# Edge stage of a graph layer: sums kept in PSUM and node numbers read from PSUM, so that no VectorE step of the loop has two SBUF inputs

## The chip, the cores and the metric

The kernel runs on one core of a Trainium2 chip. The metric is the device time of one execution in microseconds (us), and the time of a kernel is the median of its runs. The engines are TensorE (PE; its weight loads are shown apart as PEld), VectorE (DVE), ScalarE (ACT), GpSimd (POOL) and SyncE (SP, which here only issues transfers). SBUF is the large on-chip memory, PSUM the small one that TensorE writes its products to, in eight banks.

## What is computed

`x` has 12,500 nodes of 128 features; there are 200,000 edges, sorted by the node `dst` that receives them, with 128 features each. The hidden width is 256.

```python
h = relu(layernorm(x))
rel_inputs = concat([h[src], h[dst], edge_attr])   # 384 wide
rel_effects = relu(rel_inputs @ re_w1 + re_b1) @ re_w2 + re_b2
agg = segment_sum(rel_effects, dst, 12500)
out = x + relu(concat([h, agg]) @ ea_w1 + ea_b1) @ ea_w2 + ea_b2
```

The first layer's input is the sender's row, the receiver's row and the edge's features, each with its own 128 rows of `re_w1`. A second network on the nodes is computed by the reference too, but its result is not used.

## The kernel before

**Node stage.** The nodes are normalised, and a table `P_dram` with one row of 256 numbers for each node (its part of the first layer as a sender, with the bias) is written to DRAM. This takes the first 116 us or so.

**Edge stage.** The edges are cut into 112 groups of 1,792, a group into 14 tiles of 128, worked on as 7 pairs: 784 pairs in all. For one pair the engines do this:

- GpSimd gathers the senders' rows of `P_dram` into the SBUF tile `P_in`, one indirect DMA for each tile (L569): 14 for a group, 1,568 in all. `P_in` has two buffers of one group each; gathers of group g wait until the adds of group g-2 are done (`pre_ok`).
- TensorE transposes the edges' features into `eT_bank` (bank 0 or 1, columns 0 to 255; L1081). ScalarE rounds them to `ehi` (L697), VectorE takes the rest, `elo` (L918). Ten matmuls (L1099 to L1103) add the edge's and the receiver's part in `pre_bank` (bank 2 or 3), the latter with a one-hot matrix `ohT` that ScalarE makes (L667, L707).
- VectorE adds the gathered rows (L897): in, `pre_bank` and `P_in`; out, the SBUF tile `pre` (shown as `area`). ScalarE makes `hhi` = relu(`pre`), rounded (L703); VectorE makes `hlo` = relu(`pre`) - `hhi` (L911), from two SBUF tiles.
- VectorE makes the one-hot `oh` by comparing the SBUF row of node numbers `iota_free` with the SBUF column `col` (L926). TensorE sums over the edges of each node with `oh` into `sums_bank` (L1130, L1131).

SyncE loads for each group the edges' features `e_in` (896 KB), small tables and indices, and adds the group's sums into a window of rows in DRAM: it reads the window's first node into a register (L384, three times for a group), stores the sums (L448), loads the next window when that has landed (L418), loads a finished node tile's sums `S_in` (L424) and stores a finished output (L433).

**Node slots.** From group 17 on, one finished node tile for each group goes through the second layer and the output network; its small steps stand between the pairs on PE, ACT and DVE. TensorE waits for `S_in` at the second pair of a group; VectorE finishes a tile (L885) in the same place, and only then may SyncE store it.

**Order.** Every engine runs its own instructions in the order written; nothing schedules them. The order of VectorE in a step u is: add of pair u-2, `hlo` of pair u-3, `elo` of pair u, `oh` of pair u-2. TensorE in a step u: transposes of pair u+1, the ten matmuls of pair u-1, a node slot, the sums of pair u-3. `pre_bank`, `eT_bank`, `ehi`, `elo`, `oh`, `hhi` and `hlo` all have two buffers. The semaphores are named after what is done: `pre_ps` the ten matmuls, `pre_ok` the add, `hi_ok`, `lo_ok`, `oh_ok`, `sums_ps`.

Of the kernel before, what the change touches and what calls it, by code (L numbers as in the profile page):

```python
# [5 lines left out]
def bass_gnn_preln_layer_kernel(nc, x, src, dst, edge_attr, re_w1, re_b1, re_w2, re_b2,  # L6
# [18 lines left out]
    f32, f32r = mybir.dt.float32, mybir.dt.float32r  # L25
    bf16, i32 = mybir.dt.bfloat16, mybir.dt.int32
    ALU = mybir.AluOpType
# [49 lines left out]
    with ctx:  # L77
# [39 lines left out]
        class Lay:  # L117
# [37 lines left out]
        P_in = late(2, TG, HID)  # L155
        pre = late(2, 2, HID)

# [54 lines left out]
        names = """c2_in w1a_in b1_in weights_in ident0 consts zeroed dst_in first_ok lead_ok local_ok range_ok outside_ok  # L212
            faults_ok flag_ps flag_ok tail_masked row_ok local_st x_pad x_rest_in whi_ok wlo_ok fills
            stat_ok agg_ok std_ok rstd_ok shift_ok h_ok hT_ps hT_ok hT_kept0 hT_kept1 hT_kept2 hT_kept3 x_biased P_ps P_ok P_st0 P_st1 P_st2 P_st3
# [20 lines left out]
        eT_bank, pre_bank, sums_bank = bank[0:2], bank[2:4], bank[4:6]  # L235
        node_bank = bank[6:8]

        P_rows = P_dram.rearrange("(q t p) c -> q p t c", t=QUAD, p=L)
# [73 lines left out]
        with nc.Block() as block:  # L312
# [296 lines left out]
            def _(act):  # L609
# [79 lines left out]
                def edge_step(u):  # L689
# [9 lines left out]
                    if v.within(NU):  # L699
                        act.wait_ge(s.pre_ok, v.i + 1)  # L700
                        if v.least(2):
                            act.wait_ge(s.sums_ps, v.i - 1)
                        nc.scalar.activation(hhi[:, v.k % 2, :, 0:HID], pre[:, v.k % 2, :, :], ACT.Relu).then_inc(s.hi_ok, 1)  # L703
                    if u.within(NU):
# [38 lines left out]
            def _(dve):  # L743
# [144 lines left out]
                def edge_step(u):  # L888
                    v = u.back(2)
                    if v.within(NU):  # L890

                        g, b, at = v.group(PAIRS), v.k % 2, v.k % PAIRS
                        dve.wait_ge(s.pre_ps, v.i + 1)
                        dve.wait_ge(gathered[g.k % 2][at], 32 * g.uses(2))
                        if v.least(2):
                            dve.wait_ge(s.lo_ok, v.i - 1)
                        nc.vector.tensor_tensor(pre[:, b, :, :], pre_bank[b][:, :].rearrange("p (t c) -> p t c", t=2),  # L897
                                                P_in[:, g.k % 2, 2 * at:2 * at + 2, :], ALU.add).then_inc(s.pre_ok, 1)
                    g, at = u.group(PAIRS), u.k % PAIRS
                    if at == 1 and g.back(LAG + 3).within(NTR):  # L900
                        finish_tile(g.back(LAG + 3))
                    if at == 3 and g.back(LAG + 2).within(NTR):
                        take_effects(g.back(LAG + 2))
                    w = u.back(3)
                    if w.within(NU):

                        b = w.k % 2
                        dve.wait_ge(s.hi_ok, w.i + 1)
                        if w.least(2):
                            dve.wait_ge(s.sums_ps, w.i - 1)  # L910
                        nc.vector.scalar_tensor_tensor(hlo[:, b, :, 0:HID], pre[:, b, :, :], 0.0,  # L911
                                                       hhi[:, b, :, 0:HID].bitcast(f32), ALU.max, ALU.subtract).then_inc(s.lo_ok, 1)
                    if u.within(NU):
# [6 lines left out]
                    if v.within(NU):  # L920
                        g, at = v.group(PAIRS), v.k % PAIRS
                        if at == 0:
                            dve.wait_ge(col_sem[g.k % 2], 16 * g.uses(2))
                        if v.least(2):
                            dve.wait_ge(s.sums_ps, v.i - 1)
                        nc.vector.tensor_tensor(oh[:, v.k % 2, :, :], iota_free[:, :].unsqueeze(1).to_broadcast([L, 2, L]),  # L926
                                                col[:, g.k % 2, 2 * at:2 * at + 2].unsqueeze(2).to_broadcast([L, 2, L]),
                                                ALU.is_equal).then_inc(s.oh_ok, 1)
                    g, at = u.group(PAIRS), u.k % PAIRS
                    if at == 4 and g.back(-1).within(NG):  # L930
# [9 lines left out]

                def windowed():
                    q_lo(Step(0))
                    run(dve, NSTEP * PAIRS + 2, edge_step, UNROLL, EDGE_LOOPS)

# [52 lines left out]
            def _(pe):  # L997
# [76 lines left out]
                def transpose_features(u):  # L1074
                    g, at = u.group(PAIRS), u.k % PAIRS
                    if at == 0:
                        pe.wait_ge(e_sem[g.k % 2], 16 * g.uses(2))
                    if u.least(2):
                        pe.wait_ge(s.elo_ok, u.i - 1)
                    for t in range(2):  # L1080
                        mm = nc.tensor.transpose(eT_bank[u.k % 2][:, t * L:(t + 1) * L], e_in[:, g.k % 2, 2 * at + t, :], ident[:, :])  # L1081
                    mm.then_inc(s.eT_ps, 1)

                def edge_step(u):
# [3 lines left out]
                    if v.within(NU):  # L1088
# [5 lines left out]
                        if v.least(2):  # L1094
                            pe.wait_ge(s.pre_ok, v.i - 1)
                        for t in range(2):
# [36 lines left out]

                def windowed():
                    make_Q(Step(0))
                    transpose_features(Step(0))
                    run(pe, NSTEP * PAIRS + 1, edge_step, UNROLL, EDGE_LOOPS)
# [52 lines left out]
```

## Time and profile before

| | us |
|---|---|
| median of 3 runs | 2201.11 (2197.41 to 2202.03) |
| the profiled execution, its span | 2198.8 |
| PE busy | 1901.7 (86%) |
| PEld busy | 1834.9 (83%) |
| DVE busy | 1737.5 (79%) |
| POOL busy | 1613.0 (73%) |
| ACT busy | 1534.3 (70%) |

The profile is one execution; its span is 2.3 us under the median of the runs. Busy time is the union of an engine's instructions; register, branch and semaphore instructions aren't counted as busy. Matmul ends are modelled and consecutive ones overlap, so PE's busy share isn't its peak. Idle time of an engine is put down to what ended it; "issue" means that nothing in the profile was waited for. TensorE's granted clock is shown as a share of full speed.

### The profile page before, as it was taken

The numbers are of one execution on the slowest core, as the hardware profiler recorded it, in microseconds if no ns is written. First come the engines' busy times: TensorE is split into PE (matmuls) and PEld (weight loads), VectorE is DVE, ScalarE is ACT, GpSimd is POOL, SyncE is SP. The second block draws the span as 40 slices with busy tenths as digits, with TensorE's granted clock in tenths as the row PEclk, the third lists the DMA queues.
The fourth block names the chain that finished last, engine by engine and source line by source line (L and its number), as shares of the span: only waits on it lengthen the run. The fifth ranks groups of instructions, "written<-read, shape, count | busy, mean of one in ns | idle before, by whom it ended". The sixth has DMA issues, their size and how long they took to land.

```text
span 2198.8 us, 59224 instructions
## 1 busy us (share of the span) xinstructions
PE 1901.7 (86%) x14932; PEld 1834.9 (83%) x14932; DVE 1737.5 (79%) x3872; ACT 1534.3 (70%) x3792; POOL 1613.0 (73%) x1608
## 2 busy tenths in 40 slices
PE   4768788898998989889889898998889888989997
PEld 3667788798988888889889888988888888888986
DVE  6967777787878888878878788887888778878884
ACT  4656666676777777767767677776777777767774
POOL 3367777777777777777777777777777777777773
PEclk9989999999999999999999999999999999999998
DMA  8777676677776777677777677776677777777773
GB/s 244 261 231 222 203 203 204 205 207 215 206 215 201 206 226 216 195 212 223 208 195 219 206 215 212 213 218 207 208 212 212 211 210 214 213 210 218 209 216 97
DMA packets 257429, 462.80 MB, mean 210 GB/s; under 512 B 72656, under 2 KB 172536, under 8 KB 257384
## 3 DMA queue, kind: packets, MB, share of 16 engines
q1 hardware_dynamic: 181688, 256.34, 37.2%
q0 software_dynamic: 75264, 205.62, 33.9%
q8 instruction: 17, 0.28, 0.1%
q10 hardware_dynamic: 432, 0.33, 0.1%
q14 instruction: 28, 0.23, 0.0%
HBM read 397.39 MB, written 50.83 MB: 204 GB/s over the span
## 4 chain that ended last, share of the span: by engine, by line
PE 35%; SPq 24%; DMA 14%; issue 12%; POOL 8%; DVE 6%; DVEq 0%; ACT 0%; POOLq 0%; ACTq 0%
SPq L384 15%; POOL area L569 8%; DMA sums_dram<-win_out 5%; PE bank L1130 4%; PE bank L1099 4%; PE bank L1102 4%; PE bank L1100 4%; PE bank L1131 4%; PE bank L1103 4%; PE bank L1101 4%; PE bank L1081 4%; DMA S_in<-sums_dram 3%; DMA e_in<-in_edge_attr 3%; DVE hlo L911 1%; DMA area<-P_dram,idx 1%
## 5 line engine op out<-in xcount | busy, mean ns | idle before, releaser
L569 POOL DMA_INDIRECT area<-P_dram,idx x1568 | 1574.1, 1004 | 486.4 <-issue 452.4
L897 DVE TENSOR_TENSOR area<-bank,area 128x512 f32<-128x512 f32 x784 | 540.7, 690 | 330.6 <-issue 187.1
L703 ACT ACTIVATE hhi<-area 128x512 fp32r<-128x512 f32 x784 | 498.3, 636 | 402.0 <-DVE area L897 311.1
L1130 PE MATMUL bank<-hhi,oh 128*128 128x258 f32 x1568 | 482.9, 329 | 119.7 <-DVE hlo L911 119.3
L911 DVE SCALAR_TENSOR_TENSOR hlo<-area,hhi 128x512 fp32r<-128x512 f32 x784 | 537.2, 685 | 0.0
L1099 PE MATMUL bank<-whi,ehi 128*128 128x256 f32 x1568 | 516.3, 329 | 0.0
L1102 PE MATMUL bank<-Qhi,ohT 128*128 128x256 f32 x1568 | 448.4, 286 | 0.0
L1100 PE MATMUL bank<-wlo,ehi 128*128 128x256 f32 x1568 | 448.0, 286 | 0.0
L1101 PE MATMUL bank<-whi,elo 128*128 128x256 f32 x1568 | 445.2, 284 | 0.0
L1103 PE MATMUL bank<-Qlo,ohT 128*128 128x256 f32 x1568 | 442.5, 282 | 0.0
L1130 PEld LDWEIGHTS bank<-hhi,oh 128*128 128x128 f32 x1568 | 304.7, 194 | 139.0 <-DVE hlo L911 123.0
L1131 PE MATMUL bank<-hlo,oh 128*128 128x258 f32 x1568 | 418.9, 287 | 0.0
L667 ACT ACTIVATE dist<-row,minus_part 128x256 f32<-128x256 bf16 x784 | 388.2, 495 | 18.2 <-DMA row<-local_row_dram 18.2
L707 ACT ACTIVATE ohT<-dist,one_col 128x256 fp32r<-128x256 f32 x784 | 388.9, 496 | 0.0
L918 DVE TENSOR_TENSOR elo<-bank,ehi 128x256 fp32r<-128x256 f32 x784 | 329.5, 420 | 67.9 <-ACT ehi L697 65.0
L1081 PE MATMUL bank<-ident,e_in 128*128 128x128 f32 x1568 | 308.0, 279 | 40.5 <-DMA e_in<-in_edge_attr 40.0
L926 DVE TENSOR_TENSOR oh<-iota_free,col 128x256 fp32r<-128x256 f32 x784 | 328.2, 419 | 0.0
L1131 PEld LDWEIGHTS bank<-hlo,oh 128*128 128x128 f32 x1568 | 305.3, 195 | 2.7
L1100 PEld LDWEIGHTS bank<-wlo,ehi 128*128 128x128 f32 x1568 | 306.0, 195 | 0.0
L1102 PEld LDWEIGHTS bank<-Qhi,ohT 128*128 128x128 f32 x1568 | 304.4, 194 | 0.0
L1099 PEld LDWEIGHTS bank<-whi,ehi 128*128 128x128 f32 x1568 | 303.2, 193 | 0.3
L1101 PEld LDWEIGHTS bank<-whi,elo 128*128 128x128 f32 x1568 | 302.8, 193 | 0.0
(73 smaller groups left out, 2164.9 us busy)
## 6 DMA issues: line engine op xcount, KB each, us to landing
e_in<-in_edge_attr SPq DMA_DIRECT2D x112, 896.0 KB
row<-local_row_dram SPq DMA_DIRECT2D x112, 448.0 KB, 4.8
area<-P_dram,idx POOLq DMA_INDIRECT x1568
sums_dram<-zeros SPq DMA_DIRECT2D x116, 129.0 KB
win<-sums_dram SPq DMA_DIRECT2D x112, 129.0 KB
sums_dram<-win_out SPq DMA_DIRECT2D x112, 129.0 KB
P_dram<-area SPq DMA_DIRECT2D x25, 512.0 KB, 3.4
S_in<-sums_dram SPq DMA_DIRECT2D x98, 129.0 KB
```

The source lines that it names most:

```text
L569: nc.gpsimd.indirect_dma_start(out=P_in[:, b, t, :], out_offset=None, in_=P_dram[:, :], in_offset=bass.IndirectOffsetOnAxis(ap=idx[:, g.k ...
L703: nc.scalar.activation(hhi[:, v.k % 2, :, 0:HID], pre[:, v.k % 2, :, :], ACT.Relu).then_inc(s.hi_ok, 1)
L897: nc.vector.tensor_tensor(pre[:, b, :, :], pre_bank[b][:, :].rearrange("p (t c) -> p t c", t=2), P_in[:, g.k % 2, 2 * at:2 * at + 2, :], A ...
L911: nc.vector.scalar_tensor_tensor(hlo[:, b, :, 0:HID], pre[:, b, :, :], 0.0, hhi[:, b, :, 0:HID].bitcast(f32), ALU.max, ALU.subtract).then_ ...
L1081: mm = nc.tensor.transpose(eT_bank[u.k % 2][:, t * L:(t + 1) * L], e_in[:, g.k % 2, 2 * at + t, :], ident[:, :])
L1099: nc.tensor.matmul(o, ehi[:, b, of_tile], whi[:, :], start=True, stop=False)
L1100: nc.tensor.matmul(o, ehi[:, b, of_tile], wlo[:, :], start=False, stop=False)
L1101: nc.tensor.matmul(o, elo[:, b, of_tile], whi[:, :], start=False, stop=False)
L1102: nc.tensor.matmul(o, ohT[:, b, t, :], Qhi[:, g.k % 2, :], start=False, stop=False)
L1103: mm = nc.tensor.matmul(o, ohT[:, b, t, :], Qlo[:, g.k % 2, :], start=False, stop=True)
L1130: nc.tensor.matmul(o, oh[:, b, t, :], hhi[:, b, t, :], start=(at == 0 and t == 0), stop=False)
L1131: mm = nc.tensor.matmul(o, oh[:, b, t, :], hlo[:, b, t, :], start=False, stop=(at == PAIRS - 1 and t == 1))
```

## The change

Two inputs of VectorE move to PSUM, and one step moves in its order.

1. The add of the gathered rows is made in place: `pre` is now a view of `pre_bank`, input and output of the add, and the SBUF tile `pre` is gone. ScalarE and VectorE read `pre` from PSUM for `hhi` and `hlo`. So TensorE may write that bank again only after `hlo` (`lo_ok`), no longer after the add (`pre_ok`).
2. Columns 256 to 383 of both `eT_bank`s are filled once with the node numbers (two copies ahead of the loop), and `oh` is made from them and `col`. So the transposes into such a bank also wait for the `oh` that reads it (`oh_ok`).
3. `hlo` of pair u-2 is made at the end of step u, behind `oh`; it was `hlo` of pair u-3, ahead of `elo`.

```diff
-        pre = late(2, 2, HID)
...
+        pre = [b[:, :].rearrange("p (t c) -> p t c", t=2) for b in pre_bank]
+        iota_ps = [b[:, 2 * L:3 * L] for b in eT_bank]
...
-                        nc.scalar.activation(hhi[:, v.k % 2, :, 0:HID], pre[:, v.k % 2, :, :], ACT.Relu).then_inc(s.hi_ok, 1)
+                        nc.scalar.activation(hhi[:, v.k % 2, :, 0:HID], pre[v.k % 2], ACT.Relu).then_inc(s.hi_ok, 1)
...
-                        if v.least(2):
-                            dve.wait_ge(s.lo_ok, v.i - 1)
-                        nc.vector.tensor_tensor(pre[:, b, :, :], pre_bank[b][:, :].rearrange("p (t c) -> p t c", t=2),
-                                                P_in[:, g.k % 2, 2 * at:2 * at + 2, :], ALU.add).then_inc(s.pre_ok, 1)
+                        nc.vector.tensor_tensor(pre[b], pre[b], P_in[:, g.k % 2, 2 * at:2 * at + 2, :], ALU.add).then_inc(s.pre_ok, 1)
...
-                    w = u.back(3)
-                    if w.within(NU):
-
-                        b = w.k % 2
-                        dve.wait_ge(s.hi_ok, w.i + 1)
-                        if w.least(2):
-                            dve.wait_ge(s.sums_ps, w.i - 1)
-                        nc.vector.scalar_tensor_tensor(hlo[:, b, :, 0:HID], pre[:, b, :, :], 0.0,
-                                                       hhi[:, b, :, 0:HID].bitcast(f32), ALU.max, ALU.subtract).then_inc(s.lo_ok, 1)
...
-                        nc.vector.tensor_tensor(oh[:, v.k % 2, :, :], iota_free[:, :].unsqueeze(1).to_broadcast([L, 2, L]),
+                        nc.vector.tensor_tensor(oh[:, v.k % 2, :, :], iota_ps[u.k % 2].unsqueeze(1).to_broadcast([L, 2, L]),
...
+                    if v.within(NU):
+                        b = v.k % 2
+                        dve.wait_ge(s.hi_ok, v.i + 1)
+                        if v.least(2):
+                            dve.wait_ge(s.sums_ps, v.i - 1)
+                        nc.vector.scalar_tensor_tensor(hlo[:, b, :, 0:HID], pre[b], 0.0,
+                                                       hhi[:, b, :, 0:HID].bitcast(f32), ALU.max, ALU.subtract).then_inc(s.lo_ok, 1)
...
+                    dve.wait_ge(s.P_ok, 2 * NQ)
+                    dve.wait_ge(s.hT_ok, NQ)
+                    for iota in iota_ps:
+                        nc.vector.tensor_copy(iota, iota_free[:, :]).then_inc(s.iota_ok, 1)
...
+                    if u.least(4):
+                        pe.wait_ge(s.oh_ok, u.i - 3)
...
-                            pe.wait_ge(s.pre_ok, v.i - 1)
+                            pe.wait_ge(s.lo_ok, v.i - 1)
...
+                    pe.wait_ge(s.iota_ok, 2)
```

On VectorE, two pairs of the loop's steady part stand like this before (`area` is `pre` where it is written, `P_in` where it is read beside a bank):

```order
L926 TENSOR_TENSOR oh<-iota_free,col 128x256 [waits sums_ps]
L893 REGISTER_ALU
L897 TENSOR_TENSOR area<-bank3,area 128x512 [waits lo_ok,gathered1_6,pre_ps]
L911 SCALAR_TENSOR_TENSOR hlo<-area,hhi 128x2x256 [waits sums_ps,hi_ok]
L915 REGISTER_ALU
L918 TENSOR_TENSOR elo<-bank1,ehi 128x256 [waits pre_ps,ehi_ok]
L926 TENSOR_TENSOR oh<-iota_free,col 128x256 [waits sums_ps]
```

And after the change, at the same place of the loop (`area` is now `P_in` alone; L915 is `oh`, L923 is `hlo`):

```order
L896 TENSOR_TENSOR bank3<-bank3,area 128x512 [waits gathered1_6,pre_ps]
L904 REGISTER_ALU
L907 TENSOR_TENSOR elo<-bank1,ehi 128x256 [waits pre_ps,ehi_ok]
L914 REGISTER_ALU
L915 TENSOR_TENSOR oh<-bank1,col 128x256 [waits sums_ps]
L923 SCALAR_TENSOR_TENSOR hlo<-bank3,hhi 128x2x256 [waits sums_ps,hi_ok]
```

The `hlo` that follows the add in the row before belongs to the pair ahead of it; after the change it stands last in the step and belongs to the same pair and bank as the add, so it waits for the `hhi` (`hi_ok`) that this add releases.

On TensorE, the end of one pair and the start of the next before, in the same stretch of the loop:

```order
L1130 MATMUL bank5<-hhi,oh 128x258 [waits oh_ok,lo_ok]
L1131 MATMUL bank5<-hlo,oh 128x258
L1130 MATMUL bank5<-hhi,oh 128x258
L1131 MATMUL bank5<-hlo,oh 128x258
L1081 MATMUL bank0<-ident,e_in 128x128 [waits elo_ok]
L1081 MATMUL bank0<-ident,e_in 128x128
L1099 MATMUL bank2<-whi,ehi 128x256 [waits pre_ok,ohT_ok,elo_ok]
```

And after the change:

```order
L1133 MATMUL bank5<-hhi,oh 128x258 [waits oh_ok,lo_ok]
L1134 MATMUL bank5<-hlo,oh 128x258
L1133 MATMUL bank5<-hhi,oh 128x258
L1134 MATMUL bank5<-hlo,oh 128x258
L1084 MATMUL bank0<-ident,e_in 128x128 [waits oh_ok,elo_ok]
L1084 MATMUL bank0<-ident,e_in 128x128
L1102 MATMUL bank2<-whi,ehi 128x256 [waits lo_ok,ohT_ok,elo_ok]
```

Nothing has moved on TensorE; the transposes wait for one more semaphore, and the first of the ten matmuls waits for `lo_ok` in the place of `pre_ok`.

## Rows read from the trace of the kernel before

**Rows 1.** The page: span, and the gathers (line, engine, operation, count | busy, mean ns | idle before).
```profile
span 2198.8 us, 59224 instructions
...
L569 POOL DMA_INDIRECT area<-P_dram,idx x1568 | 1574.1, 1004 | 486.4 <-issue 452.4
```

**Rows 2.** Stretches ahead of, with and behind the gathers: length, busy PE, PEld, DVE, ACT, POOL.
```profile
0.00:116.20 116.20, 67.44 (x302) 51.80 (x302) 87.20 (x316) 59.82 (x152) 38.81 (x40) 0.95 0.78 256
116.20:2167.80 2051.60, 1815.28 (x14548) 1768.71 (x14549) 1643.92 (x3541) 1469.08 (x3626) 1574.13 (x1568) 0.97 0.72 211
2167.80:2198.80 31.00, 19.00 (x84) 14.37 (x82) 6.39 (x15) 5.38 (x14) 0.02 (x1) 0.68 0.12 35
```

**Rows 3.** The gathers' own line: durations min/median/max in ns; idle time ended by: us, times.
```profile
L569 POOL DMA_INDIRECT area<-P_dram,idx x1568: 942/946/1512, 116.2 to 2166.8; - x196
...
  DVE area L897: 25.0, 82
```

**Rows 4.** Timeline of VectorE and GpSimd: start us, duration us, instruction [idle before].
```profile
1203.54 0.94 POOL L569 DMA_INDIRECT area<-P_dram,idx  x1 [0.30 <-issue]
1203.63 0.68 DVE L911 SCALAR_TENSOR_TENSOR hlo<-area,hhi 128x512 fp32r<-128x512 f32 x1
...
1205.99 0.69 DVE L911 SCALAR_TENSOR_TENSOR hlo<-area,hhi 128x512 fp32r<-128x512 f32 x1
...
1206.11 1.39 POOL L569 DMA_INDIRECT area<-P_dram,idx  x1 [0.30 <-DVE area L897]
...
1207.44 0.69 DVE L897 TENSOR_TENSOR area<-bank,area 128x512 f32<-128x512 f32 x1
...
1207.80 0.94 POOL L569 DMA_INDIRECT area<-P_dram,idx  x1 [0.30 <-issue]
```

**Rows 5.** VectorE's groups of instructions in the gathers' stretch.
```profile
L897 DVE TENSOR_TENSOR area<-bank,area 128x512 f32<-128x512 f32 x782 | 539.4, 690 | 328.2 <-issue 187.1 <-PE bank L1103 125.7
L911 DVE SCALAR_TENSOR_TENSOR hlo<-area,hhi 128x512 fp32r<-128x512 f32 x781 | 535.1, 685 | 0.0
L918 DVE TENSOR_TENSOR elo<-bank,ehi 128x256 fp32r<-128x256 f32 x784 | 329.5, 420 | 67.9 <-ACT ehi L697 65.0 <-issue 1.5
L926 DVE TENSOR_TENSOR oh<-iota_free,col 128x256 fp32r<-128x256 f32 x782 | 327.4, 419 | 0.0
```

**Rows 6.** Two of ScalarE's groups of instructions, one from SBUF and one from PSUM.
```profile
L703 ACT ACTIVATE hhi<-area 128x512 fp32r<-128x512 f32 x784 | 498.3, 636 | 402.0 <-DVE area L897 311.1 <-PE bank L1131 88.6 <-issue 1.8
...
L646 ACT COPY e_in<-bank 128x512 f32<-128x512 f32 x25 | 14.1, 565 | 0.9 <-PE bank L1008 0.5 <-DMA hT_all<-e_in 0.4
```

**Rows 7.** Timeline of TensorE: first matmul of two pairs, seven pairs apart.
```profile
1187.97 0.36 PE L1099 MATMUL bank<-whi,ehi 128*128 128x256 f32 x1
...
1203.67 0.37 PE L1099 MATMUL bank<-whi,ehi 128*128 128x256 f32 x1
```

**Rows 8.** Waits in the whole span: who, for what, us in total, times, longest.
```profile
PE bank L1047 <- DMA S_in<-sums_dram: 70.2, 58, 2.5
...
PE bank L1081 <- DMA e_in<-in_edge_attr: 40.0, 43, 6.1
...
SPq L301 <- DVE o_out L885: 104.9, 62, 7.7
SPq L301 <- DVE win_out L939: 35.5, 18, 4.0
```

**Rows 9.** Timeline: relu of the pair added at 1207.44, and its bank's next matmul.
```profile
1208.60 0.65 ACT L703 ACTIVATE hhi<-area 128x512 fp32r<-128x512 f32 x1
...
1210.29 0.37 PE L1099 MATMUL bank<-whi,ehi 128*128 128x256 f32 x1
```

**Rows 10.** Timeline: an add that waited for its rows, and the next matmuls into its bank.
```profile
1214.44 0.69 DVE L897 TENSOR_TENSOR area<-bank,area 128x512 f32<-128x512 f32 x1 [2.40 <-issue]
...
1215.16 0.63 ACT L703 ACTIVATE hhi<-area 128x512 fp32r<-128x512 f32 x1 [2.33 <-DVE area L897]
...
1216.51 0.38 PE L1099 MATMUL bank<-whi,ehi 128*128 128x256 f32 x1
```

More of the change, by code:

```diff
@@ L212, in bass_gnn_preln_layer_kernel @@
         names = """c2_in w1a_in b1_in weights_in ident0 consts zeroed dst_in first_ok lead_ok local_ok range_ok outside_ok
-            faults_ok flag_ps flag_ok tail_masked row_ok local_st x_pad x_rest_in whi_ok wlo_ok fills
+            faults_ok flag_ps flag_ok tail_masked row_ok local_st x_pad x_rest_in whi_ok wlo_ok fills iota_ok
             stat_ok agg_ok std_ok rstd_ok shift_ok h_ok hT_ps hT_ok hT_kept0 hT_kept1 hT_kept2 hT_kept3 x_biased P_ps P_ok P_st0 P_st1 P_st2 P_st3
@@ L941, in windowed @@
                 def windowed():
+                    dve.wait_ge(s.P_ok, 2 * NQ)
+                    dve.wait_ge(s.hT_ok, NQ)
+                    for iota in iota_ps:
+                        nc.vector.tensor_copy(iota, iota_free[:, :]).then_inc(s.iota_ok, 1)
                     q_lo(Step(0))
+                    dve.wait_ge(s.iota_ok, 2)
                     run(dve, NSTEP * PAIRS + 2, edge_step, UNROLL, EDGE_LOOPS)
```

## The prediction

> **What bounds the kernel now.** First the stretches: the gathers run from 116.2 to 2167.8 us, 2051.6 us of the span of 2198.8; 116.2 lie ahead of them and 31.0 behind [rows 1, 2]. So the kernel is its prologue, a row of 1,568 gather instructions on GpSimd, and a tail. The question is whether GpSimd sets the pace in that stretch or follows another engine.
>
> For GpSimd, busy 1574.1 us of 2051.6 looks like an engine with a quarter of its time to spare. It hasn't. The 477.5 us left over are 0.30 us in front of each gather, put down to "issue", that is to nothing waited for; 0.30 times 1,568 is 470. Even the 25.0 us that are put down to VectorE's add are 82 times the same 0.30 [rows 3, 4]. GpSimd never waits for the consumers of its rows: it works without a pause, and two groups of buffers let it run ahead. If it gets faster, the stretch can get shorter; if it doesn't, nothing can shorten it.
>
> Against it stand the others, for a group of 7 pairs, which takes 2051.6 / 112 = 18.32 us. TensorE: when it waits for nothing, two first matmuls seven pairs apart stand 1203.67 - 1187.97 = 15.70 us apart [rows 7]. VectorE: 1643.9 / 112 = 14.7 [rows 2]. SyncE: it waits 104.9 us for finished outputs and 35.5 for sums, 1.25 us a group, so its own chain of register loads and round trips is about 17.1 us [rows 8]. That is the second longest, and the reason why TensorE waits 70.2 us for `S_in` and 40.0 for `e_in`, 1.0 us a group [rows 8]; with these TensorE needs about 16.7. VectorE's adds wait 187.1 us with nothing in the profile to wait for: these are rows that haven't landed, 1.67 us a group [rows 5]. The consumers are faster than the gathers and are held by them.
>
> **Why a gather takes as long as it does.** The median is 946 ns and the mean 1004 [rows 1, 3], so a part of them is stretched, up to 1512. The timeline shows by what. A gather that starts at 1206.11, while `hlo` runs from 1205.99 to 1206.68, takes 1.39 us; this is 0.45 over 0.94, and it ends about 0.8 us after that `hlo`. One that starts at 1203.54, with `hlo` starting behind it at 1203.63, takes 0.94, and so does one that starts at 1207.80, inside an add that reads one bank and one SBUF tile [rows 4]. So a gather is held at its start until a VectorE step with two SBUF inputs is over, and a step with one input in PSUM doesn't hold it. `hlo` and `oh` are such steps, once a pair each; the add and `elo` aren't.
>
> The Trainium skill has both sides of this. Its page "SBUF — State Buffer", section "Who interferes with whom", says that a VectorE instruction with two SBUF inputs contends with a GpSimd instruction that reads SBUF, and the whole instruction is waited for; by that, the change frees all gathers. The same section tells that `tensor_tensor` was not seen to stall a DMA, with the inference that writing descriptors needs only the write port, which such a step leaves free; by that, the change frees none. The rows side with the first; the second is rival C below.
>
> **The change part by part.**
>
> 1. GpSimd. With no step left that has two SBUF inputs, each gather takes 0.946 us, and with the 0.304 us in front of it (477.5 / 1568) 1.250. The stretch: 1568 x 1.250 = 1960 us, 91.6 less; a group 17.5 us. Everything else is judged by whether it stays under 17.5.
>
> 2. `hlo` and `oh` with one input in PSUM. By the rows a step from a bank and SBUF costs what one from SBUF alone costs: 690 against 685 ns for 512 columns, 420 against 419 for 256 [rows 5]. Nothing is added.
>
> 3. The add writes PSUM. No row shows VectorE writing there. Lower bound: as now, 690 ns; I can't exclude some tens of ns less. Upper bound: the bank can't be read and written at once, and each column takes double. 256 columns more cost 690 - 420 = 270 ns, so 512 cost 540, and the add would take 1.23 us. I take 690, since the rows show no difference between the memories on the reading side. VectorE stays at 14.7 us a group against 17.5; it stands under 17.5 up to 0.4 us more for each of 7 adds.
>
> 4. ScalarE reads `pre` in PSUM. It takes 636 ns from SBUF; a copy of the same size out of a bank takes 565 [rows 6]. Between 70 ns less and nothing; off the path either way.
>
> 5. The bank is free later. Now `pre_ok` frees it, afterwards `lo_ok`: add, relu and `hlo` lie in a row between two uses. The tightest pair I find: add at 1207.44 [rows 4], relu 1208.60 to 1209.25, the bank's next matmuls at 1210.29 [rows 9]. `hlo` would run from 1209.30 to 1209.98, as `elo` and `oh` (0.84 us together [rows 5]) fit between the add and the end of the relu. So 0.3 us is left at TensorE's fastest pace of 15.7 us a group, and at 17.5 about 0.5 more over two pairs. It costs nothing. What is queued on TensorE behind this wait is everything: sums, node slot, transposes.
>
> 6. A late gather. At 1214.44 an add starts after 2.40 us of waiting; its relu ends at 1215.79 and the bank's next matmuls start at 1216.51 [rows 10]. There, the `hlo` of the pair before stood behind the waiting add, and TensorE's sums behind that. After the change it stands ahead, so the sums don't wait; but the matmuls then need the late pair's own `hlo`: 1215.8 + 0.7 = 1216.5, plus a handoff. Within 0.1 us of today.
>
> 7. Transposes wait for `oh` of two steps back. `elo` was waited for already and `oh` follows it with its 0.42 us [rows 5]; the transposes come a step of over 2 us later. Nothing. Two copies of 128 columns ahead of the loop: under 1 us, while GpSimd's gathers have begun at 116.2.
>
> **What is late next.** The tightest is SyncE: 17.1 us against 17.5. Its 1.25 us of slack shrink to 0.4, and its register loads and round trips vary. Where a group comes late for TensorE it can catch up, since GpSimd runs ahead by up to two groups and isn't held; so single late groups cost nothing until the last ones. I allow 4 us for a backlog at the end of the gathers.
>
> **Sum.** Against the profiled execution: 116.2 + 1960.0 + 31.0 + 4 = 2111 us. It lies 2.3 us under the median of the runs; with that 2113, and I say 2112.
>
> **Rivals.**
> - A, the forecast: GpSimd's clean pace holds, 2104 to 2125. Chance 0.65.
> - B, the consumers bind. SyncE's chain gets longer in a denser stream of transfers (their share of the DMA engines goes from 0.72 [rows 2] to 0.75), and its late loads and TensorE's longer hold on the banks don't overlap. A group then takes 17.8 to 18.1 us, 0.3 to 0.6 over GpSimd's, times 112: 2112 + 30 = 2142 to 2112 + 65 = 2177. For it: 0.4 us of slack against waits of up to 7.7 us [rows 8]. Against it: GpSimd's lead covers the spread, only the mean counts. Chance 0.25.
> - C, the stretching isn't VectorE's two inputs, or a PSUM input doesn't end it; the change doesn't do what it is meant to do. Within 5 us of 2201. The gather inside the add, at 0.94 us, speaks against it. Chance 0.05.
> - D, slower: the in-place add takes double, 1.23 us. VectorE then needs 14.7 + 7 x 0.54 = 18.5 us a group, and becomes the bound, as it would from 17.5 on and slower than today from 18.3, that is from 0.51 us more an add. 0.2 x 112 = 22 us, plus waits for late rows that VectorE can't make good any more, about 0.1 us a group: 2225 to 2245. No row shows such a write, none hints at double time. Chance 0.05.
>
> **How the numbers follow.** The time is A's, 2112. A is held whole by 2103 to 2125; to hold 8 in 10 the range has to reach into B, to 2160, where some two thirds of B lie: 0.65 + 0.16 = 0.81. A measurement of this kernel tells about 0.2% from no change. Faster by more: A and B, 0.90. Same: C, 0.05. Slower: D, 0.05.
>
> **What would show it.** The gathers' durations: maximum near 950 ns and busy time near 1483 us; if the maximum stays over 1.4 us, step 1 is wrong. The adds' mean: 690 ns, or D. VectorE's wait for rows: from 187 us to about half or less; if it is gone and `S_in` or `e_in` waits have grown past 110 us, it is B. TensorE's wait in front of the ten matmuls, put down to `hlo`: near nothing, or step 5 is wrong. GpSimd's idle time in front of a gather stays 0.30; longer waits for the add mean that the consumers have fallen two groups behind.

## The result

| | before | changed |
|---|---|---|
| median of 4 runs, us | 2201.57 | 2145.86 (2139.88 to 2153.7) |
| ratio, 95% interval | | 0.9752 (0.9726 to 0.9778) |
| span of the profiled execution, us | 2198.8 | 2138.1 |

The change is worth 2.5%, 55.7 us. The forecast was 2112 with a range of 2103 to 2160: the time lies inside the range, but in the case B of the rivals and not in A, the case that the forecast went by.

The stretches of the changed kernel, cut where its gathers begin and end (columns as in [rows 2]: stretch, length, busy PE, PEld, DVE, ACT, POOL, clock, DMA share, GB/s):

```profile
0.00:116.70 116.70, 66.78 (x302) 50.84 (x302) 87.71 (x318) 59.91 (x152) 38.83 (x41) 0.96 0.77 255
116.70:2083.80 1967.10, 1772.77 (x14342) 1718.55 (x14343) 1641.85 (x3493) 1435.26 (x3576) 1486.95 (x1568) 0.98 0.73 218
2083.80:2138.10 54.30, 43.47 (x290) 38.19 (x288) 28.93 (x64) 25.63 (x65) 0.01 (x1) 0.81 0.19 60
```

The gathers' stretch is down from 2051.6 us to 1967.1 [rows 2]. The tail behind them is up from 31.0 to 54.3: when GpSimd has issued its last gather, the others still have 23 us more to do than before.

The gathers' own line of the changed kernel (durations min/median/max in ns, first and last start; idle time ended by) answers [rows 3]:

```profile
L570 POOL DMA_INDIRECT area<-P_dram,idx x1568: 943/949/1102, 116.7 to 2082.9; - x196
...
  issue: 427.0, 1398
  DVE bank L896: 53.2, 169
```

The longest is 1.10 us, where it was 1.51; it is the very first one, which took 1.10 us before too, and no other is over 0.97. In the kernel before, 366 gathers took over 1.0 us. All but that first one end between 0.81 and 0.83 us behind the end of an `hlo` or an `oh`. The timeline of GpSimd in a steady part of the changed kernel shows one gather like the other:

```profile
1664.51 0.95 POOL L570 DMA_INDIRECT area<-P_dram,idx  x1 [0.31 <-issue]
1665.76 0.95 POOL L570 DMA_INDIRECT area<-P_dram,idx  x1 [0.30 <-issue]
1667.01 0.95 POOL L570 DMA_INDIRECT area<-P_dram,idx  x1 [0.30 <-issue]
```

VectorE's and ScalarE's groups (mean ns behind the busy time) answer [rows 5] and [rows 6]:

```profile
L896 DVE TENSOR_TENSOR bank<-bank,area 128x512 f32<-128x512 f32 x784 | 544.1, 694 | 101.7 <-PE bank L1106 55.4 <-DMA area<-P_dram,idx 42.7
L923 DVE SCALAR_TENSOR_TENSOR hlo<-bank,hhi 128x512 fp32r<-128x512 f32 x784 | 538.1, 686 | 6.0 <-ACT hhi L704 0.9
L907 DVE TENSOR_TENSOR elo<-bank,ehi 128x256 fp32r<-128x256 f32 x784 | 330.1, 421 | 210.9 <-ACT ehi L698 205.1 <-issue 2.6
L915 DVE TENSOR_TENSOR oh<-bank,col 128x256 fp32r<-128x256 f32 x784 | 326.1, 416 | 0.0
```
```profile
L704 ACT ACTIVATE hhi<-bank 128x512 fp32r<-128x512 f32 x784 | 473.5, 604 | 303.7 <-DVE bank L896 217.7 <-PE bank L1134 80.1 <-issue 0.9
```

The in-place add takes 694 ns (690 before), `hlo` 686 (685), `oh` 416 (419), relu 604 (636). VectorE's idle time ahead of the adds is down from 328 us to 102, and of this 42.7 are for gathered rows, where it was 187.1. So the gathers hold the consumers far less. The timelines of GpSimd and TensorE show the same as a growing distance. These are the first gathers of groups 20 and 100, and then the first matmuls of the same groups:

```profile
467.73 0.95 POOL L570 DMA_INDIRECT area<-P_dram,idx  x1 [0.30 <-DVE bank L896]
...
1873.65 0.95 POOL L570 DMA_INDIRECT area<-P_dram,idx  x1 [0.30 <-issue]
```
```profile
474.79 0.36 PE L1102 MATMUL bank<-whi,ehi 128*128 128x256 f32 x1
...
1903.74 0.37 PE L1102 MATMUL bank<-whi,ehi 128*128 128x256 f32 x1
```

GpSimd goes from one to the other in 1405.9 us, 17.57 a group; TensorE in 1429.0, 17.86 a group. The distance between them grows from 7 to 30 us.

Who holds TensorE now (whole span; who, for what, us, times, longest), and what SyncE waits for, beside [rows 8]:

```profile
PE bank L1048 <- DMA S_in<-sums_dram: 74.5, 66, 2.7
...
PE bank L1084 <- DMA e_in<-in_edge_attr: 56.8, 62, 5.1
...
PE bank L1084 <- DVE oh L915: 36.3, 23, 2.9
...
PE bank L1102 <- DVE hlo L923: 7.8, 27, 0.3
```
```profile
SPq L302 <- DVE o_out L886: 66.8, 56, 8.1
SPq L302 <- DVE win_out L935: 24.8, 15, 3.7
```

The longer hold on the banks (L1102 waiting for `hlo`) is 7.8 us in all. The waits for `e_in` and `S_in` have grown from 110 to 131 us, with 36 more in front of the same transposes that are put down to `oh`. Of these 36, all but 6.6 us lie ahead of 455 us, where TensorE is still close behind the gathers; behind that point, where the distance grows, `e_in` and `S_in` account for 126 us. SyncE still stands idle for outputs and sums, 91.6 us or 0.82 a group. TensorE takes 17.84 us a group (the table below), and 17.84 - 0.82 is 17.0, about the 17.1 that the prediction had for SyncE's own chain.

### The profile page after: what moved, and what is told of

The parts are those of the page before. It is cut to its first block, busy times and chain, and to the rows that moved or that the text cites. A ratio compares the mean times of both kernels' runs of the same rounds, so it can differ in the third digit from the quotient of the medians.

```text
span 2138.1 us, 59898 instructions
## 1 busy us (share of the span) xinstructions
PE 1883.0 (88%) x14932; PEld 1807.6 (85%) x14932; DVE 1758.5 (82%) x3874; ACT 1520.8 (71%) x3792; POOL 1525.8 (71%) x1608
## 4 chain that ended last, share of the span: by engine, by line
SPq 30%; DMA 23%; PE 14%; issue 14%; DVE 10%; POOL 6%; ACT 2%; DVEq 1%; ACTq 0%; POOLq 0%
SPq L385 19%; DMA e_in<-in_edge_attr 11%; POOL area L570 6%; DMA sums_dram<-win_out 5%; DMA S_in<-sums_dram 3%; DMA area<-P_dram,idx 3%; DVE bank L896 2%; SPq L393 2%; PE bank L1084 2%; PE bank L1102 1%; SPq L397 1%; SPq L408 1%; PE bank L1103 1%; PE bank L1105 1%; SPq L434 1%
## 5 line engine op out<-in xcount | busy, mean ns | idle before, releaser
L570 POOL DMA_INDIRECT area<-P_dram,idx x1568 | 1487.0, 948 | 489.1 <-issue 427.0
L704 ACT ACTIVATE hhi<-bank 128x512 fp32r<-128x512 f32 x784 | 473.5, 604 | 303.7 <-DVE bank L896 217.7
L896 DVE TENSOR_TENSOR bank<-bank,area 128x512 f32<-128x512 f32 x784 | 544.1, 694 | 101.7 <-PE bank L1106 55.4
L923 DVE SCALAR_TENSOR_TENSOR hlo<-bank,hhi 128x512 fp32r<-128x512 f32 x784 | 538.1, 686 | 6.0 <-ACT hhi L704 0.9
L1102 PE MATMUL bank<-whi,ehi 128*128 128x256 f32 x1568 | 511.4, 326 | 8.3 <-DVE hlo L923 7.8
L1133 PE MATMUL bank<-hhi,oh 128*128 128x258 f32 x1568 | 474.7, 324 | 0.0
L668 ACT ACTIVATE dist<-row,minus_part 128x256 f32<-128x256 bf16 x784 | 393.0, 501 | 17.0 <-DMA row<-local_row_dram 17.0
L1084 PE MATMUL bank<-ident,e_in 128*128 128x128 f32 x1568 | 305.1, 277 | 107.8 <-DMA e_in<-in_edge_attr 56.8
L708 ACT ACTIVATE ohT<-dist,one_col 128x256 fp32r<-128x256 f32 x784 | 395.4, 504 | 0.0
L915 DVE TENSOR_TENSOR oh<-bank,col 128x256 fp32r<-128x256 f32 x784 | 326.1, 416 | 0.0
L1102 PEld LDWEIGHTS bank<-whi,ehi 128*128 128x128 f32 x1568 | 299.4, 191 | 21.4 <-issue 17.4
L698 ACT CAST ehi<-bank 128x256 fp32r<-128x256 f32 x784 | 291.7, 372 | 16.9 <-PE bank L1106 9.0
```

The lines of the kernel that those rows point to most:

```text
L570: nc.gpsimd.indirect_dma_start(out=P_in[:, b, t, :], out_offset=None, in_=P_dram[:, :], in_offset=bass.IndirectOffsetOnAxis(ap=idx[:, g.k ...
L704: nc.scalar.activation(hhi[:, v.k % 2, :, 0:HID], pre[v.k % 2], ACT.Relu).then_inc(s.hi_ok, 1)
L896: nc.vector.tensor_tensor(pre[b], pre[b], P_in[:, g.k % 2, 2 * at:2 * at + 2, :], ALU.add).then_inc(s.pre_ok, 1)
L923: nc.vector.scalar_tensor_tensor(hlo[:, b, :, 0:HID], pre[b], 0.0, hhi[:, b, :, 0:HID].bitcast(f32), ALU.max, ALU.subtract).then_inc(s.lo_ ...
L1102: nc.tensor.matmul(o, ehi[:, b, of_tile], whi[:, :], start=True, stop=False)
L1133: nc.tensor.matmul(o, oh[:, b, t, :], hhi[:, b, t, :], start=(at == 0 and t == 0), stop=False)
```

## Experiments

The kernel takes 34 us longer than the forecast, and there are two theories for it. **Theory 1**: SyncE's loads come late, and the consumers can't keep GpSimd's pace. **Theory 2**: the change's own new waits (`lo_ok` for the bank, `oh_ok`, `hlo` in the same step) slow them down. All times below are medians, with the ratio to the kernel before on the same chip; before took 2196.47 beside the first four, 2201.62 beside the next four, 2196.69 beside the last two. The times of before differ by up to 5 us between these, so kernels of different sets are best compared by their ratios. Group times are TensorE's, from the first matmuls of groups 20 and 108, divided by 88.

| kernel | us | ratio (95%) | gathers busy, us | us a group |
|---|---|---|---|---|
| changed | 2145.86 | 0.9752 (0.9726 to 0.9778) | 1487.0 | 17.84 |
| e1, in-place add and order alone | 2167.06 | 0.9863 (0.9835 to 0.9892) | 1510.7 | 18.05 |
| e2, one-hot alone | 2182.64 | 0.9923 (0.9895 to 0.9951) | 1559.9 | 18.23 |
| e3, changed + register loads from SBUF | 2108.06 | 0.9604 (0.9584 to 0.9625) | 1482.7 | 17.48 |
| e4, changed + `e_in` first | 2337.08 | 1.0641 (1.0614 to 1.0668) | 1482.5 | 20.09 |
| e5, before + register loads from SBUF | 2200.43 | 0.9993 (0.9978 to 1.0008) | 1576.6 | 18.40 |
| e6, before + new order | 2225.41 | 1.0109 (1.0087 to 1.0131) | 1585.0 | 18.43 |
| e7, changed, `hlo` in its old place | 2477.48 | 1.1253 (1.123 to 1.1276) | 1481.5 | 20.81 |
| e8, e1 + register loads from SBUF | 2131.88 | 0.9687 (0.9667 to 0.9708) | 1504.8 | 17.70 |
| e9, changed + one register load of three | 2109.23 | 0.9613 (0.9578 to 0.9647) | 1482.8 | 17.49 |
| e10, changed + output stored later | 2108.74 | 0.961 (0.9576 to 0.9644) | 1482.8 | 17.53 |

### e1, the in-place add without the one-hot

```diff
-                        nc.vector.tensor_tensor(oh[:, v.k % 2, :, :], iota_ps[u.k % 2].unsqueeze(1).to_broadcast([L, 2, L]),
+                        nc.vector.tensor_tensor(oh[:, v.k % 2, :, :], iota_free[:, :].unsqueeze(1).to_broadcast([L, 2, L]),
...
-                    if u.least(4):
-                        pe.wait_ge(s.oh_ok, u.i - 3)
...
```

The two copies of the node numbers ahead of the loop, and the waits for them, are left out as well.

> The changed kernel, with the one-hot made from the SBUF row again (two SBUF inputs) and without its wait. By the theory of held gathers: how often a gather starts inside a step, and how long it is then held, both grow with the step's length, so hlo and oh share the 91.6 us as 685 squared to 419 squared, 0.73 to 0.27. hlo's 67 us are gone, oh's 25 us stay: the gathers' busy time is near 1483 + 25 = 1508 us, the longest near 1.35 us, and a gather stretch at their pace would be 22 us longer than clean. If the consumers hold the changed kernel at 2146, much of this is covered: about 2148 to 2155. If the one-hot's new wait on TensorE (oh_ok) is what costs the changed kernel its last 30 us, this one would be as fast or faster, 2130 to 2140.

The gathers' busy time is as expected, 1510.7 us against 1508. The longest is 1.21 us, where 1.35 was expected:

```profile
L570 POOL DMA_INDIRECT area<-P_dram,idx x1568: 942/949/1212, 116.0 to 2111.3; - x196
```

The time is a miss: 2167, outside of the 2148 to 2155. I had thought that a good part of `oh`'s 28 us would be covered, since the consumers set the pace; against the changed kernel it cost 1.1%, some 24 us, nearly all. All 147 gathers over 1.0 us behind the first end 0.81 to 0.83 us behind the end of an `oh`, and none behind an `hlo`. TensorE's waits for `S_in` and `e_in` were longer too (89.8 and 68.5 us against 74.5 and 56.8), and why isn't settled. TensorE's granted clock was lower as well, 0.966 over the profiled execution against 0.978; which of the two follows from the other, no run shows. The kernel without the wait for `oh_ok` is not faster, but its gathers are slower at the same time, so this run alone doesn't clear that wait; e3 does.

### e2, the one-hot from PSUM alone

```diff
-                        nc.vector.tensor_tensor(oh[:, v.k % 2, :, :], iota_free[:, :].unsqueeze(1).to_broadcast([L, 2, L]),
+                        nc.vector.tensor_tensor(oh[:, v.k % 2, :, :], iota_ps[u.k % 2].unsqueeze(1).to_broadcast([L, 2, L]),
...
+                    if u.least(4):
+                        pe.wait_ge(s.oh_ok, u.i - 3)
...
```

The copies into `iota_ps` ahead of the loop are there as in the changed kernel.

> The kernel before, with the one-hot alone made from PSUM (two copies ahead of the loop, and TensorE's wait for oh_ok). Theory of held gathers: 25 us less on GpSimd, busy near 1549, maximum still 1.5 us (hlo holds), the time near 2202 - 25 = 2177, since GpSimd still sets the pace with 18.1 us a group. If a PSUM input doesn't free a gather: 2202.

The gathers are busy 1559.9 us, 14.2 less than before, and the span of the profiled execution is 2184.4, 14.4 less: in a kernel that GpSimd paces, what the gathers lose the kernel loses. The size was expected at 25 us. Counting each gather's excess over 0.945 us for the VectorE step that runs 0.14 us behind the gather's start, `oh` held the gathers of the kernel before for 20.7 us and `hlo` for 67.9; here it is 0.9 and 73.2. So `oh` had a little less than its share by length, and `hlo` took some of it back. All 244 gathers over 1.0 us behind the first now end 0.81 to 0.83 us behind an `hlo`. The longest gather still takes 1.47 us:

```profile
L570 POOL DMA_INDIRECT area<-P_dram,idx x1568: 942/949/1474, 115.9 to 2152.6; - x196
```

### e3, first nodes of the groups from SBUF

```diff
+                sp.dma_start(starts[:, NG - 1:NG], dst[TAIL0:TAIL0 + 1].rearrange("(o n) -> o n", o=1)).then_inc(s.starts_in, 16)
...
-                    return sp.value_load(dst[edge_slice(g, 1)].rearrange("(o n) -> o n", o=1), min_val=0, max_val=N - 1)
+                    at = slice(g.k, g.k + 1) if g.turn is None else bass.ds(g.i, 1)
+                    return sp.value_load(starts[0:1, at], min_val=0, max_val=N - 1)
...
```

> The changed kernel, with the first nodes of all groups copied once to SBUF, so that SyncE's three register loads a group read SBUF in the place of DRAM (now about 1.25 + 0.64 us each). Theory 1, the consumers are held by SyncE's late loads: its chain gets some 3 us a group shorter, TensorE's waits for e_in and S_in shrink, GpSimd's clean pace of 17.54 us a group sets the time: 2108 to 2120. Theory 2, the longer hold on the banks (lo_ok, oh_ok, hlo in the same step) is what makes a group 17.8 us: 2140 to 2146, no change.

2108.06, 4% under the kernel before, and spread over 0.4 us in its runs, where the changed kernel's spread over 14. SyncE's register loads from DRAM in the changed kernel (ns min/median/max; each use has one of either):

```profile
L385 SPq TENSOR_LOAD <-in_dst_ptr x336: 983/1226/4088, 116.2 to 2112.2; - x168
L385 SPq TENSOR_LOAD <-in_dst x336: 609/632/1542, 118.3 to 2113.3; - x168
```

and from SBUF in e3:

```profile
L390 SPq TENSOR_LOAD <-starts x336: 262/269/666, 115.7 to 2080.8; - x168
```

The stretches of e3 are those of the sum in the prediction: 116.2 us ahead, 1960.1 with the gathers (1960.0 expected) and 29.7 behind (31.0, and 4 for a backlog that isn't there).

```profile
116.20:2076.30 1960.10, 1810.59 (x14539) 1752.57 (x14540) 1666.27 (x3542) 1452.47 (x3625) 1482.68 (x1568) 0.98 0.74 220
2076.30:2106.00 29.70, 18.78 (x93) 14.22 (x91) 6.50 (x15) 5.85 (x16) 0.00 (x0) 0.73 0.12 36
```

All of the change's new waits are in this kernel, and a group takes 17.48 us. So Theory 2 falls: by themselves the waits hold nothing above GpSimd's pace. TensorE even has 101.1 us of waits in front of the transposes that are put down to `oh` (36.3 in the changed kernel); at GpSimd's pace they cost nothing. SyncE's register loads take 98 us in all, where they took 794: 6.2 us a group less, twice what I had expected.

### e4, `e_in` ahead of the group's other loads

```diff
                 def load_group(g):
                     b = g.k % 2
+                    if g.least(2):
+                        sp.wait_ge(s.eT_ps, PAIRS * (g.i - 1))
+                        apart(sp)
+                    sp.dma_start(e_in[:, b, :, :], edge_attr[edge_slice(g, GE), :].rearrange("(p t) d -> p t d", t=TG)).then_inc(e_sem[b], 16)
                     node = window(g)
...
```

The same transfer and its wait are taken out behind `row`.

> The changed kernel, with the transfer of e_in issued ahead of the group's register load, hTw and row, some 3 us earlier, and nothing else. Theory 1: TensorE's wait for e_in (56.8 us, and part of what is put down to elo and oh in front of the transposes) goes, 30 to 60 us of waits of which some come back as later S_in: 2115 to 2135. Theory 2: no change, 2140 to 2150. A third way: hTw and row now stand behind 896 KB, and the wait moves to them: 2146 or more.

The third way, and by far: 9% slower than the changed kernel. What GpSimd and TensorE wait for is this:

```profile
POOL area L570 <- DVE bank L896: 285.9, 276, 6.7
PE bank L1040 <- DMA hTw<-hT_all: 274.4, 101, 15.2
```

Of GpSimd's idle time here some 200 us are real waiting, up to 6.7 us a time: the two groups of buffers are full. It shows what a consumer that is slow enough does to the gathers. `hTw` is late because it is issued late. It goes out 5.3 us behind the store of the output (median), where it was 2.9 in the changed kernel: the issue of `e_in` now stands between, and the register load behind `e_in` takes 3.5 us in the place of 1.8. From its issue to the matmul that waits for it are 2.9 us in the median, and 2.6 in the three such waits of the changed kernel. So the way through the queue behind 896 KB isn't what costs the time.

### e5, the same loads from SBUF in the kernel before

```diff
-                    return sp.value_load(dst[edge_slice(g, 1)].rearrange("(o n) -> o n", o=1), min_val=0, max_val=N - 1)
+                    at = slice(g.k, g.k + 1) if g.turn is None else bass.ds(g.i, 1)
+                    return sp.value_load(starts[0:1, at], min_val=0, max_val=N - 1)
```

> The kernel before, with the first nodes of the groups read from SBUF: only SyncE's chain is shorter, by some 6 us a group, as in e3_after_starts. Before the change GpSimd sets the pace with its held gathers, so nothing is gained: 2190 to 2200, the gathers' busy time still near 1574 us. Together with e3_after_starts this gives the change's worth where nothing else is near the path: 92 us. If SyncE's chain was a bound before too, this would be 2175 or less.

No change: 0.9993. What is worth 1.5% after the change by the ratios (1.8% by the times) is worth nothing before it. The adds wait 223.9 us for rows here, more than before, as the consumers are quicker and GpSimd isn't:

```profile
L575 POOL DMA_INDIRECT area<-P_dram,idx x1568 | 1576.6, 1006 | 486.7 <-issue 451.5 <-DVE area L903 26.2 <-DMA P_dram<-area 9.0
L903 DVE TENSOR_TENSOR area<-bank,area 128x512 f32<-128x512 f32 x784 | 540.0, 689 | 403.0 <-issue 223.9 <-PE bank L1109 161.3 <-DMA area<-P_dram,idx 5.1
```

Between e5 and e3 stands the change alone, where only GpSimd binds: 1576.6 - 1482.7 = 93.9 us of gathers, 2201.7 - 2106.0 = 95.7 us between the two profiled spans. The prediction had 91.6.

### e6, the new order alone

```diff
-                    w = u.back(3)
-                    if w.within(NU):
...
+                    if v.within(NU):
+                        b = v.k % 2
+                        dve.wait_ge(s.hi_ok, v.i + 1)
...
+                        nc.vector.scalar_tensor_tensor(hlo[:, b, :, 0:HID], pre[:, b, :, :], 0.0,
```

> The kernel before, with hlo moved to the end of the step (same pair as the add), all in SBUF as before. The new order alone: hlo and oh still hold gathers, GpSimd's stretch stays: 2190 to 2205. If the new order by itself is what helps, 2146 or so.

2225, 1.1% slower, beyond what I expected. The profiled execution was the quickest of its runs, 2209.5 us; in it the gathers are busy 1585.0 us, 10.9 more than before, and its span is 10.7 longer:

```profile
L569 POOL DMA_INDIRECT area<-P_dram,idx x1568 | 1585.0, 1011 | 486.5 <-issue 468.4 <-DVE area L897 9.1 <-DMA P_dram<-area 9.0
```

Counted as in e2, `oh` holds the gathers for 35.7 us here (20.7 before) and `hlo` for 65.4 (67.9): in the new order more gathers start inside an `oh`. This is the profiled execution alone; the other four took 2224 to 2233 us, and no trace shows what made them longer. The order by itself isn't what helps.

### e7, `hlo` back in its old place

```diff
+                    w = u.back(3)
+                    if w.within(NU):
+
+                        b = w.k % 2
+                        dve.wait_ge(s.hi_ok, w.i + 1)
...
+                        nc.vector.scalar_tensor_tensor(hlo[:, b, :, 0:HID], pre[b], 0.0,
...
-                    if v.within(NU):
-                        b = v.k % 2
-                        dve.wait_ge(s.hi_ok, v.i + 1)
...
```

> The changed kernel with hlo back in its old place, ahead of elo, behind the add of the next pair; the bank is still free only after hlo. Then add (0.69) and hlo (0.69) lie in a row between the end of one pair's matmuls and the start of the next, where TensorE has some 0.9 to 1.3 us of other work: 0.3 to 0.5 us more for each pair, a group at 18.5 to 20 us: 2230 to 2340, slower than before, with TensorE's wait for hlo at 200 us or more. If the order is of no account: 2146.

2477, slower than the 2340 that I had as the end. The timeline of one pair (VectorE and the first and last kind of the ten matmuls) shows the ring that it closes:

```profile
1001.94 0.70 DVE L896 TENSOR_TENSOR bank<-bank,area 128x512 f32<-128x512 f32 x1 [0.93 <-PE bank L1108]
1002.55 0.68 DVE L909 SCALAR_TENSOR_TENSOR hlo<-bank,hhi 128x512 fp32r<-128x512 f32 x1
...
1003.38 0.36 PE L1104 MATMUL bank<-whi,ehi 128*128 128x256 f32 x1 [0.23 <-DVE hlo L909]
...
1004.52 0.27 PE L1108 MATMUL bank<-Qlo,ohT 128*128 128x256 f32 x1
```

The ten matmuls wait for `hlo`, which stands behind the add of the other bank's pair, which waits for that pair's matmuls: 1.4 + 0.7 + 0.7 us, with the handoffs 2.9 here and 2.97 on average, once for every pair, 20.8 us a group. The gathers are as short as in e3, 1481.5 us, and wait for the consumers. So the move of `hlo` is no side matter: of the two orders tried, the bank's later release pays only in the new one.

### e8, e1 with the loads from SBUF

The edits of e1 and of e3 together.

> e3_after_starts with the one-hot from the SBUF row again. Nothing but the gathers' pace is near the path, so what oh holds shows whole: e1_pre_only's gathers were busy 1511 us against 1483 in e3_after_starts, so 28 us more than its 2108: 2133 to 2138, where the same step cost 21 us between the changed kernel and e1_pre_only.

2131.88, just under the range. Here, with nothing else near the path, `oh`'s two SBUF inputs cost 23.8 us against e3 (1.1% by the times, 0.9% by the ratios), and the gathers are 22.1 us longer. All 106 gathers over 1.0 us behind the first end 0.82 to 0.83 us behind an `oh`.

### e9, one register load of three

```diff
-                    node = window(g)
+                    node = window_kept(g)
```

(`window_kept` reads `starts` as in e3; the other two uses still read DRAM.)

> The changed kernel, with one of the three register loads a group (the one ahead of hTw, row and e_in) from SBUF, the other two from DRAM: a third of e3_after_starts. SyncE's chain is some 2 us a group shorter, 15 against 17.0. If the chain as a whole is what comes late, that is enough to bring the consumers under 17.54 us a group: 2108 to 2116. If the two loads behind it, ahead of the window, are what counts: 2130 or more.

2109.23. The register loads take 644 us in all against 794, so 1.3 us a group off SyncE's register loads do what 6.2 us do.

### e10, the output stored behind the next loads

```diff
                     if g.within(NG):
                         load_group(g)
+                    late = g.back(LAG + 4)
+                    if late.within(NTR):
+                        store_out(late)
...
-                    if t.back(1).within(NTR):
-                        store_out(t.back(1))
...
```

> The changed kernel, all register loads from DRAM, but SyncE stores a finished output behind the next group's loads, no longer ahead of them, so that its wait for the output (66.8 us in the changed kernel) holds back no load. SyncE's own chain stays at 17.0 us a group, the same transfers, the same bytes. If it is the coupling of SyncE and TensorE, each waiting for the other in turn, that makes 17.8 us out of a chain of 17.0 and matmuls of 15.7: a group at GpSimd's 17.54, 2110 to 2125. If the chain's mean length alone matters, or the bandwidth of the transfers: 2140 to 2150.

2108.74, with the register loads nearly as slow as in the changed kernel (773 us in all against 794). SyncE's wait for outputs, which now stands behind the next group's loads, is 11.7 us:

```profile
SPq L302 <- DVE win_out L936: 21.9, 15, 4.3
SPq L302 <- DVE o_out L887: 11.7, 4, 8.7
```
```profile
PE bank L1049 <- DMA S_in<-sums_dram: 51.7, 47, 2.7
...
PE bank L1085 <- DMA e_in<-in_edge_attr: 21.3, 19, 5.7
```

`S_in` and `e_in` are waited for 73 us, against 131 (with 55.5 us put down to `oh` in front of the transposes, against 36.3). SyncE's chain takes 17.53 - 0.30 = 17.2 us a group in it, no less than in the changed kernel. So neither the chain's mean length nor the transfers' bandwidth (their share of the DMA engines is 0.74, more than the changed kernel's 0.73) made a group 17.84 us. Nor did TensorE's granted clock, which was 0.975 over this profiled execution, 0.978 in e3 and 0.978 in the changed kernel. It was the coupling: SyncE stood still for TensorE's output at a moment at which the next loads were its next step, and TensorE then stood still for the loads. The timeline of the changed kernel has a group in which `S_in` came late (SyncE's transfers and TensorE's wait):

```profile
1686.17 0.35 SPq L449 DMA_DIRECT2D sums_dram<-win_out  x1
...
1689.85 0.35 SPq L425 DMA_DIRECT2D S_in<-sums_dram  x1
1690.51 0.36 SPq L434 DMA_DIRECT2D out_x<-o_out  x1
...
1693.16 0.44 PE L1048 MATMUL bank<-ident,S_in 128*128 128x128 f32 x2 [2.48 <-DMA S_in<-sums_dram]
...
1693.62 0.52 SPq L393 DMA_DIRECT2D hTw<-hT_all  x1
...
1695.11 0.33 SPq L401 DMA_DIRECT2D e_in<-in_edge_attr  x1
```

The store of the output, L434, stands between `S_in` and the next group's loads. From it to `hTw` are 3.1 us, most of them register loads, and to `e_in` 4.6. In this group the store didn't wait, 0.66 us behind `S_in`; each time that it waits, all the loads behind it come later by as much. That this reaches TensorE can be counted. Of the 86 stores between 470 and 2000 us, 25 were issued more than 1.46 us behind `S_in`. In the 17.8 us behind such a store TensorE stood still for 1.28 us ahead of its transposes on average, and for 0.55 us behind the others.

## Why the prediction was right and where it missed

The range held, but the case that the forecast stood on did not: A ended at 2125, and 2146 lies 21 us beyond it. The time is inside the range only because the range reached into B.

- **GpSimd sets the pace before the change, at 18.3 us a group.** Right: e5 took 6 us a group off SyncE's register loads and gained nothing.
- **A gather is held at its start by a VectorE step with two SBUF inputs, and by no other.** Right. The changed kernel's gathers are at 949 ns in the median and never near 1.5 us, and undoing one half of the change brings back its part: 22 to 28 us of busy time for `oh` (e1 and e8 against e3), 77 us for `hlo` (e2 against e3). With that the trace and the runs stand with the first statement of the Trainium skill's page "SBUF — State Buffer", section "Who interferes with whom", that a VectorE instruction with two SBUF inputs contends with a GpSimd instruction that reads SBUF. Its inference that a `tensor_tensor` leaves the writing of descriptors alone doesn't carry over to these gathers: `oh` is a `tensor_tensor`.
- **Part 1, 1568 x 1.250 = 1960 us.** Right as a pace, 1960.1 in e3. In the changed kernel it is 1967.1: 2.7 us more of idle time, nearly all of it in six pauses behind 1700 us, when the buffers were full, and 4.3 us more of busy time. Each gather takes 949 ns there in the median and 946 in e3. The 3 ns are in e1, e2 and e8 too and not in e10; no run shows where they come from.
- **Parts 2 to 4.** Right: 686 and 416 ns for the two steps; 694 for the add in place, 4 more, so rival D had no ground; relu 32 ns less, inside the bounds of 0 to 70.
- **Parts 5 to 7.** They cost nothing at GpSimd's pace: e3 runs at 17.48 us a group with all of these waits in it, 33.2 us for `hlo` and 101.1 for `oh`. In the changed kernel they are 7.8 and 36.3 us. What the prediction didn't say is how much hangs on the place of `hlo` (e7).
- **"What is late next ... I allow 4 us for a backlog."** This is the step that failed. The backlog was 23.3 us (tail 54.3 against 31.0), where 4 were allowed. With the 7.1 us in the gathers' stretch (part 1) and 0.5 in the prologue it makes up the difference: 2111.2 - 4 + 23.3 + 7.1 + 0.5 = 2138.1, the span of the profile. I had taken the loop's floor as the longest of three means: TensorE 16.7, SyncE 17.1, GpSimd 17.5. Each mean was about right (SyncE's chain was 17.0). But SyncE and TensorE wait for each other in turn, so that the lateness of one is passed on to the other; the two together needed 17.84. GpSimd's lead covers the consumers' spread only while their mean is under its own, and it wasn't.
- **The rivals.** B came true in its place, its sign (`S_in` and `e_in` waits past 110 us) and its time of 2142 to 2177, with a chance of 0.25 against 0.65 for A. The two reasons that it gave didn't: SyncE's chain got no longer (17.0 us; DMA share 0.73, where B had 0.75), and the waits for the bank are 7.8 us. A is what e3, e9 and e10 show, at 2108 to 2109. The sum for the range counts two thirds of B up to 2160; by length it is half, so the range held 0.78 and not 0.81.

## What to carry to other kernels

Before a VectorE step with two SBUF inputs is called free, look at what GpSimd does beside it: gathers that start inside such a step are held until it ends, and where GpSimd never idles but for a constant gap, all of this is on the path. Where one input can lie in PSUM, that costs 4 ns a step at most here. When a bound is lifted by little, the next is not the longest mean of the others: look for two engines that wait for each other in turn, and take the wait out of the queue that has loads behind it; e10 gained 1.5% over the changed kernel (by the ratios) by moving one store.

## What the runs showed beyond that

An add in place in a PSUM bank costs nearly the same as one from PSUM to SBUF, 694 against 690 ns. A register load out of DRAM takes SyncE 1.23 + 0.63 us in the median, and the two steps take up to 4.1 and 1.5 us; out of SBUF it is one load of 0.27 us. And a transfer of 896 KB issued 3.6 us earlier made the kernel 9% slower (e4): the register load behind it took twice as long, the small transfer behind that was issued 2.4 us later, and TensorE waited for it 101 times, 2.7 us on the mean.
